# Key-key and key-query products of a chunk as one product of 192 moving columns, in eight items of two chunks

## What was changed

Keys and queries of a head lie in one buffer `kq`, per chunk 128 key columns and behind them 64 query columns; `kraw` and `qraw` are views of it. The items `gram` and `qk` become `pair`: for a chunk, one product with the keys stationary and the 192 columns of keys and queries moving. A `pair` covers two chunks (384 columns of a bank), so FIRST has eight of them for a head. VectorE reads each bank twice: 2 x 128 columns into `aT`, 2 x 64 columns into `mq`. Counts of semaphores follow from that; ScalarE and GpSimd address the new layout; the gather of `aT` for the first half of the chunks now waits for the fourth pair, that of the second half for the eighth.

```diff
--- before.py
+++ after.py
@@ -102,7 +102,7 @@
 
 
 FIRST, LAST = "first", "last"
-FILL = {FIRST: {"B": four("gram") + four("qk")},
+FILL = {FIRST: {"B": [("pair", n) for n in range(BC // 2)]},
         0: {"A": [("dx", 0), ("dx", 1), ("ex", 0), ("ex", 1)]},
         1: {"E": [("out", 0)], "B": [("vtok", 0)]},
         2: {"B": [("vtok", 1)]},
@@ -224,8 +224,8 @@
     qn = sb("qn", [P, HEADS, TT_N])
     factor = sb("factor", [P, TT_N])
     vraw = sb("vraw", [P, 2 * T])
-    kraw = sb("kraw", [P, 2 * T])
-    qraw = sb("qraw", [P, T])
+    kq = sb("kq", [P, BC, MU + STEPS])
+    kraw, qraw = kq[:, :, 0:MU], kq[:, :, MU:MU + STEPS]
     dx = sb("dx", [P, BC, STEPS])
     ex = sb("ex", [P, BC, STEPS])
     dm = sb("dm", [P, BC, STEPS])
@@ -258,7 +258,7 @@
     zero = oT[:, 0, :]
     zero_done, slots_zeroed = sem("zero_done"), sem("slots_zeroed")
     t["slots_zeroed"] = slots_zeroed
-    xn = kraw[:, :].rearrange("p (n d) -> p n d", n=TT_N)
+    xn = kq[:, :, :].rearrange("p m c -> p (m c)")[:, 0:2 * T].rearrange("p (n d) -> p n d", n=TT_N)
 
     masks_in = sem("masks_in")
     mix_in = sem("mix_in")
@@ -364,7 +364,7 @@
             eng.sem_inc(n, 1)
 
 
-    left = {"gram": at_done, "qk": qk_used, "kend": kend_done, "vtok": vtok_done, "p32": p32_done, "t32": t32_done, "x32": x32_done,
+    left = {"pair": qk_used, "kend": kend_done, "vtok": vtok_done, "p32": p32_done, "t32": t32_done, "x32": x32_done,
             "p64": p64_done, "t64": tt_done, "dx": dx_done, "ex": ex_done, "out": acc_done, "gate": gate_done}
 
     def bank_free(pe, kind, h, n):
@@ -439,7 +439,7 @@
         def gather(B):
 
             for u in range(2):
-                sp.wait_ge(at_done, 4 * B.h + 2 * u + 2)
+                sp.wait_ge(at_done, 8 * B.h + 4 * u + 4)
                 for q in range(BLOCKS):
                     rows_ = slice(q * NB, (q + 1) * NB)
                     sp.dma_start(diag[q][:, 8 * u:8 * u + 8, :], aT[rows_, 2 * u:2 * u + 2, :, rows_].rearrange("p b c n -> p (b c) n")).then_inc(a_out, 16)
@@ -468,9 +468,10 @@
                 tile_in(s - 1)
             if s == HEADS:
 
-                sp.wait_ge(at_done, 4 * HEADS)
-                sp.wait_ge(qk_used, 4 * HEADS)
+                sp.wait_ge(at_done, 8 * HEADS)
+                sp.wait_ge(qk_used, 8 * HEADS)
                 sp.wait_ge(qe_done, 2 * HEADS)
+                sp.wait_ge(kt_copied, 4 * HEADS)
                 sp.wait_ge(sq_done, 6 * HEADS)
                 sp.wait_ge(silu_done, 10 * HEADS)
                 sp.dma_start(t["simb"], dram["sim"].rearrange("n p m -> p n m")).then_inc(simb_in, 16)
@@ -624,20 +625,16 @@
             if kind == "out":
                 out_proj(X, n, bank).then_inc(b_mm, 1)
                 return
-            if kind in ("gram", "qk", "vtok", "kend"):
+            if kind in ("pair", "vtok", "kend"):
                 b = n
                 if b == 0 and kind != "kend":
-                    pe.wait_ge(silu_done, 10 * h + {"gram": 4, "qk": 6, "vtok": 10}[kind])
+                    pe.wait_ge(silu_done, 10 * h + {"pair": 6, "vtok": 10}[kind])
                 if kind == "kend":
                     pe.wait_ge(kt_copied, 4 * h + 4)
-                for c in range(CH):
+                for c in range(2 if kind == "pair" else CH):
                     out = bank[:, c * P:(c + 1) * P]
-                    kc = kraw[:, (b * CH + c) * MU:(b * CH + c + 1) * MU]
-                    if kind == "gram":
-                        last = mm(out, kc, kc, start=True, stop=True)
-                    elif kind == "qk":
-                        at = (b * CH + c) * STEPS
-                        last = mm(bank[:, c * STEPS:(c + 1) * STEPS], kc, qraw[:, at:at + STEPS], start=True, stop=True)
+                    if kind == "pair":
+                        last = mm(bank[:, c * (MU + STEPS):(c + 1) * (MU + STEPS)], kraw[:, 2 * n + c, :], kq[:, 2 * n + c, :], start=True, stop=True)
                     elif kind == "kend":
                         last = nc.tensor.transpose(out, kT[par][:, c, n, :], ident)
                     else:
@@ -646,7 +643,7 @@
                 last.then_inc(b_mm, 1)
                 return
             if kind == "p32":
-                pe.wait_ge(at_done, 4 * h + 2 * n + 2)
+                pe.wait_ge(at_done, 8 * h + 4 * n + 4)
                 pe.wait_ge(x1_done, 2 * h + 2)
             elif kind == "t32":
                 pe.wait_ge(p32_done, 2 * h + n + 1)
@@ -704,7 +701,7 @@
                 pe.wait_ge(u_done, 4 * h + c + 1)
                 if c == 0:
                     pe.wait_ge(qe_done, 2 * h + 2)
-                    pe.wait_ge(qk_used, 4 * h + 4)
+                    pe.wait_ge(qk_used, 8 * h + 8)
                     pe.wait_ge(kend_done, 3 * h + 3)
                     if h:
                         pe.wait_ge(r_done, 12 * h)
@@ -841,18 +838,23 @@
             half = p % 2
             if p == 0 and some(A.h):
                 act.wait_ge(sq_done, 6 * A.h)
-                item_done(act, "qk", A.h - 1, 3)
+                item_done(act, "pair", A.h - 1, 7)
                 act.wait_ge(kt_copied, 4 * A.h)
             if p == 4 and some(A.h):
                 act.wait_ge(qe_done, 2 * A.h)
             if p == 6 and A.h:
                 item_done(act, "vtok", A.h - 1, 3)
             dst = {0: kraw, 1: kraw, 2: qraw, 3: vraw, 4: vraw}[p // 2]
+            src, chunks, j = y[half][:, :, :].rearrange("p b t -> p (b t)"), slice(half * 8, half * 8 + 8), (0, 1, 0, 0, 1)[p // 2]
             if p // 2 == 2:
-                out = qraw[:, half * 512:(half + 1) * 512]
+                out = qraw[:, chunks, :]
+            elif p // 2 < 2:
+                out = kraw[:, chunks, :].rearrange("p m (t j) -> p m t j", j=2)[:, :, :, j]
             else:
-                out = dst[:, :].rearrange("p (t j) -> p t j", j=2)[:, half * 512:(half + 1) * 512, (0, 1, 0, 0, 1)[p // 2]]
-            a(out, y[half][:, :, :].rearrange("p b t -> p (b t)"), ACT.Silu).then_inc(silu_done, 1)
+                out = dst[:, :].rearrange("p (t j) -> p t j", j=2)[:, half * 512:(half + 1) * 512, j]
+            if p // 2 <= 2:
+                src = src.rearrange("p (m t) -> p m t", t=STEPS)
+            a(out, src, ACT.Silu).then_inc(silu_done, 1)
 
         def gates(B, i, bank):
             if B.h >= 2:
@@ -863,7 +865,7 @@
             if kind == "dx" and i == 0:
                 nc.scalar.preload_act_table_set(LN_EXP)
                 if A.h:
-                    act.wait_ge(at_done, 4 * A.h)
+                    act.wait_ge(at_done, 8 * A.h)
                     act.wait_ge(dm_done, 2 * A.h)
             if kind == "ex" and i == 0 and A.h:
                 act.wait_ge(qe_done, 2 * A.h)
@@ -876,8 +878,8 @@
             if i == 0 and (not isinstance(A.h, int) or A.h >= 2):
                 act.wait_ge(oss_mm, A.h - 1)
             act.wait_ge(silu_done, 10 * A.h + (4 if i < 4 else 6))
-            src = kraw[:, i * 512:(i + 1) * 512] if i < 4 else qraw[:, (i - 4) * 512:(i - 3) * 512]
-            a(sq[i % 2], src, ACT.Square).then_inc(sq_done, 1)
+            src = kraw[:, 4 * i:4 * i + 4, :] if i < 4 else qraw[:, (i - 4) * 8:(i - 3) * 8, :]
+            a(sq[i % 2].rearrange("p (m c) -> p m c", m=4 if i < 4 else 8), src, ACT.Square).then_inc(sq_done, 1)
 
         def out_square(C, head):
 
@@ -889,8 +891,8 @@
         def sigmoids():
 
             act.wait_ge(simb_in, 16)
-            act.wait_ge(at_done, 4 * HEADS)
-            act.wait_ge(qk_used, 4 * HEADS)
+            act.wait_ge(at_done, 8 * HEADS)
+            act.wait_ge(qk_used, 8 * HEADS)
             act.wait_ge(kt_copied, 4 * HEADS)
             act.wait_ge(mix_in, 48)
             a(gam[:, 1:2], gam[:, 0:1], ACT.Sigmoid).then_inc(gam_done, 1)
@@ -907,7 +909,7 @@
                 if b == 0 and (not isinstance(B.h, int) or B.h >= 2):
                     act.wait_ge(ks_mm, 3 * (B.h - 1))
                     item_done(act, "kend", B.h - 2, 2)
-                a(kT[B.par][:, b, :, :].rearrange("p c n -> p (c n)"), kraw[:, b * 512:(b + 1) * 512], ACT.Copy).then_inc(kt_copied, 1)
+                a(kT[B.par][:, b, :, :], kraw[:, b * CH:(b + 1) * CH, :], ACT.Copy).then_inc(kt_copied, 1)
 
         def item(kind, n, B):
             if kind not in ("vtok", "p32", "t32", "x32", "p64", "t64", "dx", "ex", "gate"):
@@ -1104,25 +1106,24 @@
 
         def item(kind, n, B):
             b = n
-            if kind not in ("gram", "qk", "kend", "out"):
+            if kind not in ("pair", "kend", "out"):
                 return
             item_done(dve, kind, B.h, n)
             bank = bankB[bank_of(kind, B.h, n)][:, :]
             if kind == "out":
                 out_add(B, n, bank)
                 return
-            if kind == "gram":
-                if b == 0:
+            if kind == "pair":
+                b, cs = n // 2, slice(n % 2 * 2, n % 2 * 2 + 2)
+                both = bank[:, 0:2 * (MU + STEPS)].rearrange("p (c x) -> p c x", c=2)
+                if n == 0:
```

(19 more changed lines are left out.)

## What the kernel has to compute

```python
# x (4, 256, 256); 8 heads of 128; two key/value pairs a token; 4 taps of causal convolution
q = l2norm(conv_silu(x @ Wq)) / sqrt(128)         # one query a token
k = l2norm(conv_silu(x @ Wk))                     # two keys a token
v = conv_silu(x @ Wv)
def step(state, inp):                             # over the 256 tokens
    q_t, k_t, v_t, b_t, g_t = inp
    state = state * exp(g_t)
    for j in range(2):
        corr = einsum('bhk,bhkv->bhv', k_t[:, j], state)
        u = (v_t[:, j] - corr) * b_t[:, j]
        state = state + einsum('bhk,bhv->bhkv', k_t[:, j], u)
    return state, einsum('bhk,bhkv->bhv', q_t, state)
```

## The kernel as it stood

| | before |
|---|---|
| median of three runs | 946.26 us (945.72 to 947.09) |
| the profiled execution: its time, its span | 951.51 us, 949.5 us |
| TensorE busy | 849.2 us (89%) |
| VectorE busy | 527.4 us (56%) |
| ScalarE busy | 391.3 us (41%) |
| GpSimd busy | 348.5 us (37%) |
| the chain that ended last, by engine | PE 76%, DVE 10%, ACT 6%, issue 4% |
| mean granted clock of TensorE | 0.946 |

### One profiled run, no edit

The page is one execution under the profiler, slowest core; times in us unless marked ns, Lnnn a source line. Parts: engine busy times, 40 slices in busy tenths (PEclk is TensorE's granted clock), DMA queues, the critical chain, the costliest instruction groups (busy, mean ns, idle before and its releaser), DMA issues.

```text
span 949.5 us, 16704 instructions
## 1 busy us (share of the span) xinstructions
PE 849.2 (89%) x5816; PEld 597.6 (63%) x5817; DVE 527.4 (56%) x1221; ACT 391.3 (41%) x839; POOL 348.5 (37%) x654
## 2 busy tenths in 40 slices
PE   4869999999999999999999876874999999999992
PEld 3344566766766856866667765763666677667762
DVE  3664747878868868878778764465511111111113
ACT  2736746655654654565565323102222222222220
POOL 0158268357555564573682570003330000000005
PEclk9987999999999999999999995797999999999997
DMA  8221230131031021021201301009563001100104
GB/s 206 73 41 27 72 81 8 17 78 17 9 79 23 11 70 23 13 67 24 51 2 23 90 1 28 1 1 374 213 223 134 28 28 33 33 29 26 33 23 127
DMA packets 102595, 57.91 MB, mean 61 GB/s; under 512 B 64192, under 2 KB 98048, under 8 KB 102528
## 3 DMA queue, kind: packets, MB, share of 16 engines
q1 hardware_dynamic: 99488, 51.62, 19.8%
q0 software_dynamic: 1536, 4.20, 1.4%
q10 hardware_dynamic: 1504, 1.20, 0.4%
HBM read 42.45 MB, written 14.55 MB: 60 GB/s over the span
## 4 chain that ended last, share of the span: by engine, by line
PE 76%; DVE 10%; ACT 6%; issue 4%; POOL 2%; DMA 1%; SPq 0%; POOLq 0%; ACTq 0%; DVEq 0%
PE bank L1598 16%; PE bank L581 13%; PE bank L1643 9%; PE bank L715 3%; PE bank L589 3%; DVE y L1053 3%; PE bank L749 3%; PE bank L640 3%; PE bank L700 3%; PE bank L719 2%; PE bank L714 2%; PE bank L595 2%; PE bank L1630 2%; PE bank L674 2%; PE bank L686 2%
## 5 line engine op out<-in xcount | busy, mean ns | idle before, releaser
L1053 DVE SCALAR_TENSOR_TENSOR y<-bank,cwh,y 128x510 f32<-128x510 f32 (+2 forms) x240 | 177.6, 744 | 78.9 <-ACT y L836 75.2
L581 PE MATMUL bank<-xnT,wbuf 128*128 128x512 f32 x320 | 165.2, 642 | 5.3 <-DVE y L1053 4.7
L1598 PE MATMUL bank<-f_wgu,f_xgT 128*128 x368 | 118.8, 466 | 0.0
L1857 DVE TENSOR_TENSOR f_act<-f_sg,bank 128x352 f32<-128x352 f32 x62 | 32.2, 521 | 143.8 <-PE bank L1598 141.4
L1369 POOL TENSOR_TENSOR term<-inv,blk 128x126 f32<-128x126 f32 (+22 forms) x248 | 87.8, 354 | 43.9 <-DMA blk<-a_blocks 25.1
L1932 POOL DMA_INDIRECT f_back<-slots_y,f_slot x16 | 15.4, 963 | 231.4 <-DMA slots_y<-f_yb 224.8
L581 PEld LDWEIGHTS bank<-xnT,wbuf 128*128 128x128 f32 x320 | 57.4, 199 | 66.8 <-issue 53.7
L1372 POOL TENSOR_TENSOR inv<-inv,term 128x126 f32<-128x126 f32 (+22 forms) x248 | 91.6, 369 | 19.4
L1705 ACT ACTIVATE f_sg<-bank 128x352 f32<-128x352 f32 x62 | 28.7, 464 | 161.0 <-PE bank L1598 152.7
L1643 PE MATMUL bank<-f_wdn,f_actT 128*128 (+1 forms) x372 | 91.5, 388 | 0.9 <-ACT f_actT L1718 0.8
L1598 PEld LDWEIGHTS bank<-f_wgu,f_xgT 128*128 128x128 f32 x368 | 66.2, 190 | 36.8 <-issue 7.6
(11 more groups left out here) (208 smaller groups left out, 1585.2 us busy)
## 6 DMA issues: line engine op xcount, KB each, us to landing
f_wgu<-in_exp_gu SPq DMA_DIRECT2D x8, 1408.0 KB, 8.6
f_wdn<-in_exp_dn SPq DMA_DIRECT2D x8, 640.0 KB, 9.7
blk<-a_blocks SPq DMA_DIRECT2D x16, 256.0 KB, 3.9
slots_x<-oT SPq DMA_DIRECT2D x24, 128.0 KB, 1.8
f_xg<-slots_x SPq DMA_DIRECT2D x24, 128.0 KB, 2.0
slots_y<-f_yb SPq DMA_DIRECT2D x23, 128.0 KB, 1.7
a_blocks<-aT SPq DMA_DIRECT2D x64, 32.0 KB, 1.6
inverses<-inv SPq DMA_DIRECT2D x16, 128.0 KB, 3.0
```

The costliest lines, as they stand in the source:

```text
L581: last = mm(bankA[p % 2][:, :], wbuf[A.par][:, kt, wblk, :], xnT[:, kt, (p % 2) * 512:(p % 2 + 1) * 512], start=kt == 0, stop=kt == 1)
L1053: v.scalar_tensor_tensor(out=y[p % 2][:, :, k:], in0=src[:, :, 0:SEQ - k], scalar=cwh[A.par][:, cb, 3 - k:4 - k], in1=y[p % 2][:, :, k:], ...
L1598: last = mm(gu[c][:, 0:FFH], xt[:, k, :], wgu[:, e, k, at:at + FFH], start=k == 0, stop=k == 1)
L1857: v.tensor_tensor(av[:, par, half * FFH:(half + 1) * FFH], sg[:, half, :], gu[2 * half + 1][:, 0:FFH], ALU.mult).then_inc(f_act, 1)
```

## On the chip

New time over old: 0.9952, so close to no change.

| | before | changed |
|---|---|---|
| median of 20 runs each | 946.53 us | 942.42 us (936.96 to 954.39) |
| ratio to before, 95% interval | | 0.9952 (0.9928 to 0.9975) |
| the profiled execution: its time, its span | 951.51 us, 949.5 us | 940.37 us, 938.3 us |
| TensorE busy | 849.2 us | 835.7 us |
| VectorE busy | 527.4 us | 530.1 us |

The time fell by 4.1 us, half of the 8 us forecast.

What follows compares the result with a forecast made beforehand. It took TensorE and VectorE passing three PSUM banks in each step's opening as the limit, VectorE held by the output gate. TensorE going on about 1.1 us earlier, over eight steps, gives some 8 us: 938.5 us, range 931 to 945.

Steps and rivals of the forecast that it cites:

- 8 us forecast: Whole kernel: eight steps together save some 8 us, giving 938.5 us; chance of faster 0.82.
- The saving of 1.1 us a step: Opening of each head's step: TensorE goes on about 1.1 us earlier; sums, decays and projections move up with it.
- The late start of VectorE: Opening: VectorE is held by the output gate until 327.59 us and only then evicts.
- last pair wait for VectorE: End of the opening: last pair needs the bank freed after the fifth item, at 331.1, and ends at 331.8.
- VectorE's price of the half evictions: Opening: half items evicted at about 0.42 plus 0.29 us, 5.7 us for eight against 4.3, ending at 333.3 as before.
- idle time of 0.47 us: Kernel before, opening: VectorE said to idle 0.47 us before each eviction, its last ending at 333.38 us.
- The late gather: Decayed key-key blocks complete at about 333.0 instead of 330.1, GpSimd inversion 2.9 us later; should fit before use at 378.4.
- Eight steps: Whole kernel: the opening's saving of about 1.1 us counted in all eight steps, some 8 us.

Runs made afterwards that it cites:

- second comparison: Changed kernel run again without edit, against the kernel before: median 946.39 us of 12, ratio 0.9981 (0.9945 to 1.0016).
- both waits filled: Changed kernel plus unread 512-column products before the fourth pair and the last decay item, from the third step on: 933.2 us over four executions, ratio to before 0.9881.

## Review

### Why the prediction was right in direction and about double in size

**Main cause.** The kernel got faster because each chunk's keys are loaded into TensorE for one product and not for two; that took 1.23 us off six of the eight steps, about 7.4 us, of which some 3 us went to a lower clock and 4.1 us were left. Before, the same 128 keys were loaded into TensorE twice for each chunk, once for 128 moving columns and once for 64. A pass of 64 columns took nearly as long as one of 128, about 0.115 us (32 passes in 3.68 us) beside 0.12 (24 in 2.94), so the second product cost nearly as much as the first. Its weight loads filled that time:

```profile
329.13 3.65 PEld L640 LDWEIGHTS bank<-qraw,kraw 128*128 128x128 f32 x32
```

A product of 192 columns comes at about 0.16 us a pass (a pair's four passes every 0.65 us), and TensorE leaves the opening of a step at 7.00 us instead of 8.23. With the second product and its load put back alone, in the new layout and the new eight items, it left at 8.16 us and the kernel took 955.45 us. So the gain in the opening is the dropped product with its load, and not the smaller items; why that kernel came out 8.8 us above the kernel before is not known. That the load and not the pass itself sets the 0.115 us is read from the loads' row and was not tested. The Trainium skill, in "TensorE: Matmul & The Clock Gate" under "LDWEIGHTS (loading the stationary operand)", gives a load as the columns of the stationary operand over 1.2 GHz, an estimate of 107 ns for 128; the 114 ns of a load in the row above are 7% more.

**The saving of 1.1 us a step.** Forecast: VectorE, held by the output gate, sets the pace of the opening, so that of TensorE's smaller work only about 1.1 us shows. Measured: 1.23 us, kept unchanged up to the projections and in the length of a whole step at full clock, 66.87 to 65.64 us. The late start of VectorE was right; TensorE's wait for the first eviction grew from 0.68 to 1.33 us. But VectorE set the pace only up to that wait, which ended 3.55 us into the step instead of 3.62. Behind it TensorE went at its own pace, 20 passes in 3.45 us instead of 40 in 4.61, where the forecast had its last pair wait for VectorE. That 1.1 came so near 1.23 is in part luck.

**VectorE's price of the half evictions.** Forecast: 0.71 us a pair, 5.7 us in all, ending as late as before. Measured: single durations as forecast (0.41 and 0.28 us), but the starts overlap, so that a pair takes 0.53 us. VectorE caught up by the fourth pair and ended 1.0 us earlier in the step than before. (In the kernel before, its idle time of 0.47 us stood before the last three of its evictions and not before each.) This missed on the safe side: the last pairs went at TensorE's pace of 0.65 us.

**The late gather.** Forecast: the decayed key-key blocks are complete later, so their inversion on GpSimd starts 2.9 us later, and its margin holds. Measured: 2.5 us later (16.33 us into the step instead of 13.84), and the blocks still came before they were used, with 3.52 us from the end of the queue's work on them to their use instead of 7.15.

**Eight steps.** This step failed: the saving was counted eight times (8 x 1.1 us is 8.8, put at some 8). Six of the eight gave the 1.23 us. In the first step the decays behind the opening wait for GpSimd, which builds their input after its own chain: 12.55 us into the step before, 12.56 after. In the last the 1.23 us were there 12.8 us into the step and were lost at once to the clock, which stayed at its lower level for 6.8 us instead of 3.4. So in steps of equal clock the change is worth about 7.4 us; that this is near the 8 us forecast comes from a saving a step that was put too low and a number of steps that was put too high.

**The clock, which the prediction left out.** This is the larger part of the miss. In three or four of the six steps from the second to the seventh, in the profiles of either kernel, the clock falls to half for 3.4 us just behind the opening, where TensorE waits 1.1 us for ScalarE among the decays; each fall makes a step 1.7 us longer. The changed kernel's mean granted clock was 0.941 (20 executions, and 12 in a second comparison), that of the kernel before 0.946 (29, and 0.947 over another 29). A difference of 0.005 over 942 us is 0.005 x 942 / 0.5 = 9.4 us at the lower level, up to 4.7 us of time where TensorE sets the pace. The single executions say the same: a straight line of time against mean clock, one for 58 executions of the kernel before and one for 30 of the changed one, gives 947.6 and 940.8 us at a clock of 0.945, 6.8 us apart, and 6 to 7 us of time for each 0.01 of clock. With TensorE kept busy by products that nothing reads, both kernels rose to 0.951 or 0.952, and took 940.9 and 933.2 us: 7.0 to 7.7 us apart, as at equal clock, but known to no better than 5 us, as the second rests on four executions. So by this account about 7 us were gained and about 3 given back to the clock, and the measured 4.1 us (and 1.8 us in the second comparison, with an interval that includes zero) are what is left.

**What stays open.** Why the changed kernel falls to the lower level more often. Its longer wait for the first eviction is not the reason: with that wait alone filled the clock was 0.940 and the time 942.78 us. Nor is it the dropped load, since with the load put back the clock was 0.941 as well, over six executions. What the changed forms have in common is the layout, the eight items and the later gather; which of these counts is not known. One place of the extra time at the lower level is seen, the last step, with 6.8 us in both profiles of the changed kernel and 3.4 in both of the kernel before. With only the wait for the first eviction filled it was 6.8 us, with both waits filled or with the load put back 3.4, in one profile each. The rest is not placed. Behind the openings there is no difference to see: from the third step to the seventh, two and four of five steps of the kernel before had a fall, and three and three of the changed one. These falls are a small part anyway: with the second step's, 10 to 14 us of some 100 at the lower level in an execution (102 and 106 us in the two profiles of the kernel before, 114 and 96 in those of the changed one).

### What to carry to other kernels

Products that share a stationary operand are worth joining when the moving side is short: here passes of 64 and of 128 columns both came every 0.115 to 0.12 us, the time of a load, and one of 192 every 0.16 us. Read the saving at the place where the next work starts, not in the busy time (TensorE's fell by 13.5 us in the profiles, the time at equal clock by about 7), and step by step: here the first step of the pipeline waited for another engine, and the last lost the gain to the clock. On a TensorE-bound kernel compare the mean granted clock of many executions on both sides before the time is explained; here a wait of 1.1 us, behind which the clock halved, cost another 1.7 us, and products that nothing reads, put into such waits, showed what the clock costs.

### What the hardware showed that was not expected

A wait of 1.11 us, with TensorE busy 0.89 of 2 us around it, was followed by 3.4 us at 1.2 GHz in three of five steps of the changed kernel in each of two profiled executions, and in two and four of five of the kernel before; with the wait filled, in none of the steps from the fourth to the seventh, in one profile of either kernel. The Trainium skill, in "TensorE: Matmul & The Clock Gate" under "A second HAM failure mode: psum-queue depth-cycling", tells of short idle times between groups of products, as PSUM banks go in turn, that let the clock swing between its two levels; these rows agree, and put the price of one fall at 1.7 us. A wait is not all that counts: behind the same 2.8 us wait for VectorE in the last step, the lower level lasted 6.8 us in the changed kernel and 3.4 in the kernel before, in both profiles of each.
